# Last sequence routed from a centred projection in turned form; next layer's input normalised in both forms and chosen by mask; middle parts on ScalarE

**Profile.** How to read it: one execution, slowest core, us unless ns; L and a number is a source line. 1 busy time by engine, 2 the same in 40 slices (tenths; PEclk the granted TensorE clock), 3 DMA queues, 4 the chain that set the end, 5 groups by cost and what they waited for, 6 DMA issues and landing times.

```text
span 531.1 us, 9866 instructions; the slowest of 8 cores (527.2 to 531.1 us)
## 1 busy us (share of the span) xinstructions
PE 477.9 (90%) x3178; PEld 156.3 (29%) x3178; DVE 451.3 (85%) x666; ACT 354.7 (67%) x739; POOL 194.5 (37%) x350
## 2 busy tenths in 40 slices
PE   7789999988999999999999999898887966888975
PEld 3122222222332232323223222321222731111533
DVE  5798999987999999999999989899979448884485
ACT  3038887877788878878887777688786121878221
POOL 5827135512643273164328225501145033111123
PEclk9799999999999999999999999999999899799999
DMA  1442320132032103202410320121000005000000
GB/s 40 99 81 80 82 44 21 34 75 46 3 76 45 36 11 77 65 6 70 91 36 7 82 48 22 31 62 44 2 6 9 1 5 116 1 4 3 0 2 20
DMA packets 25698, 21.00 MB, mean 40 GB/s; under 512 B 8296, under 2 KB 23216, under 8 KB 25648
## 3 DMA queue, kind: packets, MB, share of 16 engines
q1 hardware_dynamic: 24688, 19.59, 16.0%
q10 hardware_dynamic: 960, 0.79, 0.7%
HBM read 4.43 MB, written 0.26 MB: 9 GB/s over the span
## 4 chain that ended last, share of the span: by engine, by line
PE 61%; DVE 16%; issue 11%; ACT 6%; POOLq 3%; DMA 2%; POOL 1%; DVEq 0%; SPq 0%; ACTq 0%
PE ps_pv L1184 21%; PE ps_ring L1164 19%; DVE negmax L1383 7%; ACT prob L985 5%; PE ps_s L1168 5%; PE ps_ring L1248 4%; PE ps_ring L1295 2%; PE ps_ring L1237 2%; PE ps_ring L1257 2%; PE ps_ring L1099 2%; DVE stats L1402 1%; PE ps_ring L1206 1%; PE ps_ring L1305 1%; PE ps_pv L1105 1%; POOLq L683 1%
## 5 line engine op out<-in xcount | busy, mean ns | idle before, releaser
L1383 DVE TENSOR_REDUCE negmax<-ps_s 128x2 f32<-128x1024 f32 x288 | 344.9, 1212 | 31.6 <-PE ps_s L1168 26.3
L985 ACT ACTIVATE prob<-ps_ring 128x512 f32<-128x512 f32 x576 | 309.7, 604 | 66.2 <-PE ps_ring L1164 60.5
L1164 PE MATMUL ps_ring<-qkx 64*128 64x512 bf16 x576 | 190.0, 387 | 17.5 <-ACT prob L985 5.9
L1168 PE MATMUL ps_s<-qkx 64*128 64x512 bf16 x576 | 188.3, 390 | 5.6 <-DMA qkx<-parts 3.4
L1184 PE MATMUL ps_pv<-prob,vx 128*32 128x512 f32 (+1 forms) x1248 | 157.1, 579 | 3.7 <-ACT prob L985 1.3
L1164 PEld LDWEIGHTS ps_ring<-qkx 64*128 64x128 bf16 x576 | 42.4, 93 | 184.1 <-issue 86.0
L658 POOL TENSOR_TENSOR negparts<-negmax,one 128x16 bf16<-128x16 f32 (+1 forms) x40 | 10.1, 252 | 190.0 <-DVE negmax L1383 171.8
L1105 PE MATMUL ps_pv<-zeros,identb 128*128 128x512 bf16 x151 | 43.2, 412 | 12.8 <-POOL identb L855 2.6
L1168 PEld LDWEIGHTS ps_s<-qkx 64*128 64x128 bf16 x576 | 40.4, 93 | 14.6 <-DVE negmax L1383 6.5
L995 ACT ACTIVATE negT<-ps_ring 64x128 bf16<-64x128 bf16 (+1 forms) x38 | 10.2, 270 | 44.6 <-PE ps_ring L1206 44.6
L1184 PEld LDWEIGHTS ps_pv<-prob,vx 128*32 128x32 f32 x1248 | 25.5, 108 | 44.6 <-issue 28.8
(11 more groups left out here) (241 smaller groups left out, 438.7 us busy)
## 6 DMA issues: line engine op xcount, KB each, us to landing
qkx<-parts SPq DMA_DIRECT2D x204, 64.0 KB, 2.0
x_before<-in_x SPq DMA_DIRECT2D x8, 256.0 KB, 2.9
qkx<-negT SPq DMA_DIRECT2D x72, 8.0 KB
w_sb<-in_w SPq DMA_DIRECT2D x2, 512.0 KB
qkx<-zeros SPq DMA_DIRECT2D x28, 32.0 KB, 1.9
qkx<-parts ACTq DMA_DIRECT2D x12, 64.0 KB, 2.2
out<-prob SPq DMA_DIRECT2D x2, 128.0 KB, 1.8
raw<-in_wd SPq DMA_DIRECT2D x1, 176.0 KB, 3.2
```

The lines of the kernel that those rows point to most:

```text
L985: sc.activation(prob[:, b % P_RING, hh, :], ps_side[bank], ACT.Exp).then_inc(copied[bank], 1)
L1164: te.matmul(ps_side[bank], kx[slot][rows, h2, P * kt:P * (kt + 1)], qx[slot][rows, h2, :], start=True, stop=True).then_inc(filled[bank], 1)
L1168: last = te.matmul(out, q, k, start=True, stop=True)
L1383: ve.tensor_reduce(negmax[:, unit % 2, u + 1 - PAIR:u + 1], ps_s[pair_place(unit, u)][:], X, ALU.max, negate=True).then_inc(max_done, 1)
```

**Starting point.**

| what | value |
|---|---|
| median of 3 runs | 531.98 us (531.86 to 532.34) |
| the profiled execution's own time | 532.78 us |
| its span, slowest core (core 2) | 531.1 us |
| busy share: TensorE, VectorE, ScalarE, GpSimd | 90%, 85%, 67%, 37% |
| unit 7 without scores of a next unit | about 393 to 409 us |
| turn from unit 7 to unit 8 | about 409 to 441 us: TensorE busy 25.01, VectorE 15.92, ScalarE 5.03 us |
| first maxima of unit 8 begin | 441.26 us |
| weight copies of ScalarE in the turn (`wgu_T`, `wd_T`) | 0.46, 0.46, 0.49 us |

**Reference program.**

```python
x = x + attention0(layernorm(x))            # 8 sequences x 512 tokens x 128, 16 heads of 8
x = x + experts(layernorm(x))               # 8 experts, top 1
x = x + attention1(layernorm(x))
x = x + fp4_mlp(layernorm(x))

# experts(): a token is kept only if its expert has room, counted over all tokens of all sequences
idx  = argmax(layernorm(x) @ Wr + br)
mask = one_hot(idx, E)
pos  = cumsum(mask, axis=0) * mask
mask = mask * (pos < C)                     # C = 8 * 512 / 8
out  = gate * mask_flat * (relu(x @ W1[idx] + b1[idx]) @ W2[idx] + b2[idx])
```

**Change tried.**

- The last counted sequence (unit 7): the projection's output is kept centred in PSUM (weights and bias have their mean taken off, the input as well), once in token rows and once turned. ScalarE squares and sums the rows, GpSimd makes the reciprocal deviation of the sums, and the logits come from the unscaled turned form, scaled afterwards.
- The last four expert groups (`y`, `gated`) move from behind unit 7's projection to steps 69 to 85 of unit 7. Behind them VectorE makes the full sum, its statistics, both normalised forms of the next input (with and without the experts) and their difference; when `taken` is known it picks one form per token.
- The own part of the count is summed ahead of the wait for the tally.
- For unit 8's q and k ScalarE writes the first and the middle part, VectorE the two differences, straight from PSUM; the float copy `qk_f` is not made for this unit. The scale is folded into the weight.
- `wround` is cut in three and, with `wT`, moves from unit 7 and the turn to steps 8 to 33 of unit 8. Of the matmuls on zeros, 12 of 17 go in the turn's first half, and 12 of 16 in its second, ahead of the transposes.

```diff
+PROJECT_LAST = [(94, ("open",)), (100, ("proj",)), (101, ("projT",)), (101, ("square",)), (102, ("deviation",)),
+                (103, ("copyT",))]
...
-ROUTE = [(102, ("stats", 2)), (104, ("ln", 2)), (113, ("xT", 2)), (117, ("logits",)), (119, ("top",)),
-         (121, ("equal",)), (123, ("rank",)), (125, ("argmax",)), (127, ("tally",))]
+ROUTE = [(117, ("logits",)), (119, ("top",)), (121, ("equal",)), (123, ("rank",)), (125, ("argmax",)), (127, ("tally",))]
...
-YSTEP = {(t, a): (5 * U + 52, 6 * U + 12, 6 * U + 48, 6 * U + 52)[2 * t + a] if t < 2 else (LAST - 1) * U + 101
+YSTEP = {(t, a): (5 * U + 52, 6 * U + 12, 6 * U + 48, 6 * U + 52)[2 * t + a] if t < 2 else (LAST - 1) * U + (69, 75, 80, 85)[2 * t + a - 4]
          for t in range(NT) for a in range(2)}
 EXPERTS += [(at, ("y", *n)) for n, at in YSTEP.items()]
-EXPERTS += [(at + (13 if n[0] > 1 else 3), ("gated", *n)) for n, at in YSTEP.items()]
-
+EXPERTS += [(at + 3, ("gated", *n)) for n, at in YSTEP.items()] + [(60, ("centre", 0))]
...
+BOTH = START[LAST - 1] - START[LAST]
 PREPARE_LAST = [
-    (-60, ("count",)), (-59, ("x2",)), (-43, ("stats", 1)), (-42, ("ln", 1)), (-38, ("xT", 1)), (-36, ("k",)),
-    (-35, ("q",)), (-34, ("qsplit",)), (-34, ("ksplit",)), (-31, ("v",)), (-30, ("xb",)), (-32, ("xbc",)),
+    (BOTH + 88, ("full",)), (BOTH + 88, ("stats", 1)), (BOTH + 89, ("ln", 1)), (BOTH + 90, ("forms",)),
+    (-60, ("count",)), (-59, ("choose",)), (-38, ("xT", 1)), (-36, ("k",)), (-35, ("q",)),
+    (-34, ("remain", 1)), (-34, ("remain", 0)), (-34, ("middle", 1)), (-34, ("low", 1)), (-34, ("middle", 0)),
+    (-34, ("low", 0)), (-31, ("v",)), (-30, ("x2",)), (-30, ("xb",)), (-29, ("xbc",)),
...
-WEIGHTS = [(82, ("centre",)), (65, ("wscale",)), (67, ("wval",)), (78, ("wmagic",)), (80, ("wround",)), (103, ("wT", 0)), (118, ("wT", 1)),
-           (122, ("wT", 2))]
+WEIGHTS = [(82, ("centre", 1)), (65, ("wscale",)), (67, ("wval",)), (78, ("wmagic",))]
+WEIGHTS += [(START[LAST] - START[LAST - 1] + at + 8 * n, (kind, n)) for kind, at in (("wround", 8), ("wT", 17))
+            for n in range(3)]
...
-    LAST - 1: [(99, ("warm", 5, "turned")), (112, ("warm", 4, "rstd2")), (114, ("warm", 3, "xn2")),
-               (118, ("warm", 5, "logits"))],
-    LAST: [(-59, ("warm", 7, "count")), (-43, ("warm", 5, "stats1")), (-39, ("warm", 4, "rstd1")),
+    LAST - 1: [(118, ("warm", 5, "logits"))],
+    LAST: [(-59, ("warm", 4, "count")),
...
+                    if kind == "deviation":
+
+                        wait_copied(pool, ("proj",), unit)
+                        gp.tensor_scalar(var_eps[:, 2, :], sumsq[:], 1.0 / D, EPS, ALU.mult, ALU.add)
+                        pool.drain()
+                        gp.tensor_tensor(rstd[:, 2, :], var_eps[:, 2, :], power[:], ALU.pow).then_inc(rstd_ready[2], 1)
...
-                        gp.tensor_tensor(wval, wval, wmagic, ALU.add)
+                        gp.tensor_tensor(wval[:, of], wval[:, of], wmagic[:, of], ALU.add)
                         pool.drain()
-                        gp.tensor_tensor(wval, wval, wmagic, ALU.subtract)
+                        gp.tensor_tensor(wval[:, of], wval[:, of], wmagic[:, of], ALU.subtract)
                         pool.drain()
-                        gp.tensor_tensor(blocks(wgrid, IP), blocks(wval, IP), bcast(wscale[:], BLOCK), ALU.mult)\
-                          .then_inc(w_ready, 1)
+                        gp.tensor_tensor(blocks(wgrid[:, of], IP), blocks(wval[:, of], IP), bcast(wscale[:, of], BLOCK),
+                                         ALU.mult).then_inc(w_ready, 1)
...
+                        of = ("again",) if unit == LAST else ("proj",)
+                        bank = BANK[of, unit]
+                        wait_filled(act, of, unit)
                         for t in range(NT):
-                            last = sc.activation(xg[:, t, :], ps_side[bank][:, P * t:P * (t + 1)], ACT.Square,
-                                                 accum_out=sumsq[:, t:t + 1])
+                            last = sc.activation(squares[:, P * t:P * (t + 1)], ps_side[bank][:, P * t:P * (t + 1)],
+                                                 ACT.Square, accum_out=sumsq[:, t:t + 1])
                         last.then_inc(copied[bank], 1)
...
-                        if unit != OWN:
+                        if OWN < unit < LAST:
...
+                    if kind == "middle":
+                        j = piece[1]
+                        wait_copied(act, ("qk"[j],), unit)
+                        sc.activation(parts[:, 3 * j + 1, :], qk_rest[:, j, :], ACT.Copy).then_inc(parts_ready[j], 1)
...
+                        if unit == LAST - 1:
+                            wait_side_free(step, ("proj",), unit)
+                            te.matmul(ps_side[BANK[("proj",), unit]][:], ident[:],
+                                      xb[unit % 2][:].rearrange("p t d -> p (t d)"), start=True, stop=False)
+                            wait_side_free(step, ("projT",), unit)
+                            for t in range(NT):
+                                te.matmul(ps_side[BANK[("projT",), unit]][:, P * t:P * (t + 1)],
+                                          xb[unit % 2][:, t, :], ident[:], start=(t == 0), stop=False)
...
+                    elif kind == "projT":
+                        te.matmul(ps[:], wo_c[layer][:], oT[:], start=False, stop=True).then_inc(ps_filled, 1)
...
                     if kind == "count":
-
-
-                        pe.wait_ge(tally_ready, 1)
                         for t in range(NT):
                             for of in range(NT):
                                 te.matmul(ps[:, E * t:E * (t + 1)], (upto_here if of <= t else before)[:],
-                                          own_maskb[:, of, :], start=(of == 0), stop=False)
-                            for of in range(NT):
-                                last = te.matmul(ps[:, E * t:E * (t + 1)], onesb[:], tallyb[:, of, :], start=False,
-                                                 stop=(of == NT - 1))
+                                          own_maskb[:, of, :], start=(t == of == 0), stop=False)
+
+                        pe.wait_ge(tally_ready, 1)
+                        for of in range(NT):
+                            last = te.matmul(ps[:, 0:NT * E].rearrange("p (t e) -> p t e", t=NT), onesb[:],
+                                             tallyb[:, of, :].unsqueeze(1).to_broadcast([P, NT, E]),
+                                             start=False, stop=(of == NT - 1))
                         last.then_inc(ps_filled, 1)
...
+                    if kind == "copyT":
+                        wait_filled(dve, ("projT",), unit)
+                        bank = BANK[("projT",), unit]
+                        ve.tensor_copy(xT_routed[:], ps_side[bank][:]).then_inc(copied[bank], 1)
...
+                        elif unit == LAST - 1:
+                            wait_filled(dve, piece, unit)
+
+                            dve.wait_ge(rstd_ready[2], unit + 1)
+                            ve.tensor_tensor(logit, ps[:, 0:NT * E].rearrange("p (t e) -> p t e", t=NT),
+                                             bcast(rstd[:, 2, :], E), ALU.mult)
+                            dve.drain()
+                            ve.tensor_tensor(logit, logit, br_sb[:].unsqueeze(1).to_broadcast([P, NT, E]), ALU.add)\
+                              .then_inc(ps_copied, 1)
...
+                    if kind == "full":
+                        dve.drain()
+                        ve.tensor_tensor(x2[:], x1_own[:], routed[:], ALU.add)
+                    if kind == "forms":
+
+                        dve.wait_ge(xn_ready[2], 1)
+                        for t in range(NT):
+                            ve.tensor_scalar(xg[:, t, :], x1_own[:, t, :], own_norm[:, 0, t:t + 1],
+                                             own_norm[:, 1, t:t + 1], ALU.subtract, ALU.mult)
+                        dve.wait_ge(xn_ready[1], 1)
+                        dve.drain()
+                        ve.tensor_tensor(xc[:], xn[:], xg[:], ALU.subtract)
+                    if kind == "choose":
                         dve.drain()
                         for t in range(NT):
-                            ve.scalar_tensor_tensor(out=x2[:, t, :], in0=routed[:, t, :], scalar=taken[:, t:t + 1],
-                                                    in1=x1_own[:, t, :], op0=ALU.mult, op1=ALU.add)
+                            last = ve.scalar_tensor_tensor(out=xn[:, t, :], in0=xc[:, t, :], scalar=taken[:, t:t + 1],
+                                                           in1=xg[:, t, :], op0=ALU.mult, op1=ALU.add)
+                        last.then_inc(form_chosen, 1)
...
+                    if kind == "remain":
+                        j = piece[1]
+                        bank = BANK[("qk"[j],), unit]
+
+                        dve.wait_ge(parts_ready[j], 3 * unit + 1)
+                        ve.scalar_tensor_tensor(out=qk_rest[:, j, :], in0=ps_side[bank],
```

(79 more changed lines are left out.)

40 lines of the change are left out of this document (25 added, 15 removed).

**Outcome.** New time over old: 1.0078, so slower.

The changed kernel is slower: 537.19 us median against 531.92 us, ratio 1.0078, 95% interval 1.0064 to 1.0093, which is about 4.1 us. The plain median of 537.19 counts one run of 565.79 us in the chip's slower state, and the ratio leaves it out. The forecast was 529.4.

The account below looks back on a forecast made before the run. The prediction took the turn's serial chain, which nothing overlaps, to bound the span. Minus 11 there, plus 6.7 before the turning and plus 1.8 in the last sweep gave about minus 2.5: 529.4 us, between 525.5 and 533.2.

Parts of the forecast that it names:

- The chain from the last PV turning to the first maxima: Turn between the layers: four savings claimed, 4.4, 0.8, 4.2 and 1.7 us, summing to minus 11 us.
- statistics ahead of routing: Projection's end to logits: raw projection and logit matmuls run beside ScalarE's squares and GpSimd's power, 8.2 to 3.8 us, minus 4.4.
- count 0.8: Own-mask counts in the turn come early and a cast goes: minus 0.8 us.
- second normalising: After the masked sum: choosing between two ready forms replaces what lay from 426.20 to 430.43, minus 4.2 us.
- middle parts: Unit 8's q and k: ScalarE makes the middle parts and one read of PSUM goes, minus 1.7 us.
- a projection at full clock: Projection in the turn, read at half clock (2.04 us for eight passes): a possible extra gain of 1 us.
- The expert groups in the tail and VectorE's block: Before the last PV turning: four groups in a busy tail and VectorE's 6.5 us behind them, together plus 6.7 us.
- The weight transposes in the last sweep: Last attention sweep: three weight transposes and their ScalarE copies leave an idle gap for it, plus 1.8 us.
- The strongest way to the other side: Groups stretch the tail fully, VectorE's block wholly behind: 10 us, sweep 3, time 534; slower overall given 0.18.

**Why the prediction was wrong.**

The main cause of the measured outcome is the clock of TensorE in the turn. VectorE's new work behind the last expert group keeps it from turning the last PV result, TensorE has nothing to do for 3.9 us, and then runs a large part of the shortened chain at 1.2 GHz: 6.8 to 13.7 us of 22.1 to 23.9 in seven cores, 20.5 of 27.3 in the slowest. The work that had kept TensorE busy there is gone as well, 12 of 17 and 12 of 16 matmuls on zeros and four expert groups; with it TensorE was busy for 8.66 to 8.85 of the 9 us from 413 to 422 in the kernel before. With 28 matmuls on zeros put into the gaps, and nothing else changed, the kernel went from 1.0078 to 0.9982 of the time before (each against the kernel before, run beside it), 5.1 us, more than the whole loss of 4.1. The Trainium skill says in "TensorE: Matmul & The Clock Gate", section "HAM oscillation — how this bites in real kernels", that a wait between bursts of matmuls can put the array back to half clock, so that the next burst starts cold; the section tells it of waits for DMA, and here the wait is for VectorE. The trace agrees that the fall follows the wait: in the slowest core the granted clock was 1.00 over 3.70 us without a matmul and 0.57 over the 8.30 us behind them. The burst did not start cold there, though: the fall came 1.2 us into it. And the wait is not the whole cause. With it alone filled the clock still fell in seven of eight cores, behind gaps of at most 0.88 us. What was left to gain even at full clock was small, since the work that made the chain short had to be done ahead of it.

Point by point:

- *The chain from the last PV turning to the first maxima would lose 11 us* (statistics ahead of routing 4.4, count 0.8, second normalising 4.2, middle parts 1.7). This is the step that failed. It took the durations of the kernel before, where TensorE ran at full clock in seven of eight cores, with warming matmuls in its gaps, and kept them for a kernel in which the gaps are longer and these matmuls are gone. The change lost 7.6 us in the median core and 3.5 in the slowest. With the gaps filled and the clock at 1.00 the terms are 4.7, 0.4, 4.1 and 1.2, together 10.3: the mechanism and nearly the size were right, at a clock that the kernel did not have. The prediction even counted a projection at full clock as a possible gain of 1 us and gave no price to a fall. That gain was read from the slowest core alone, where the projection took 2.04 us; in core 0 of the same execution it took 1.13 us, so seven cores had nothing to gain there.
- *The expert groups in the tail and VectorE's block would cost 6.7 us before the turning.* Measured 6.8: the tail from the weight maxima to the last PV product grew by 4.0 and the hold-up behind it by 2.8. Right in size. But its second consequence, the idle TensorE behind it, was not followed up. With the block left out altogether the kernel took 0.9957 of the time before, 6.4 us less than the change, of which 3.4 is the hold-up itself.
- *The weight transposes in the last sweep would cost 1.8 us.* From first maxima to the end the kernel takes 2.0 us more; with rounding and transposes put back it takes 0.4 more than before. The size is met, in part by luck, since some of it is clock. In cores whose clock did not fall there, the first part of this sweep grew by 1.1 us (34.76 to 35.84); in cores where it fell for the same length of time before and after, by 1.4 to 2.1. Why a fall costs more there after the change is open.
- *Not seen at all:* 1.6 us in the earlier sweeps. The centring of the first projection's weights was put beside the first unit's scores, where VectorE had only 1.1 us idle in 23, and the six small operations made the kernel 1.0 us late. GpSimd's copies of weights, dearer by the scale, lie where the rest of it, 0.7 us, comes in. With both taken out unit 7 was back at its old time; they were not taken out one by one.
- *The slowest core.* The forecast was made on one core. The eight cores lie within 3.9 us in the kernel before, within 8.0 in the changed kernel and within 2.4 with the gaps filled, and the time is that of the last one.
- *The strongest way to the other side,* a tail stretched by the groups' full length with the block wholly behind it, named 10 us for what measured 6.8, and 3 for the last sweep, which took 2.0 more. The kernel came out slower by another road.

Added up in the median core: 1.6 + 4.0 + 2.8 − 7.6 + 2.0 = 2.8 us, and the rest of the 4.1 to 4.8 between the slowest cores is the spread between cores, with the clock in the chain as its largest part. The forecast had 6.7 − 11 + 1.8 = −2.5. Of the 5.3 us between the two, 1.6 are the earlier sweeps, 2.7 the clock (10.3 less 7.6), 0.7 the terms of the chain at full clock and the rest the small misses of the other two.

What stays open: which of the removed warming matmuls counts. With the long wait alone filled the clock still fell behind the logits in seven of eight cores; with 12 more matmuls spread over the chain it fell in none before the first maxima. The gaps behind the projection, behind the logits and behind the count were filled together, not one by one.

**What to carry to other kernels.**

Work taken off a serial chain on one engine can leave TensorE with longer gaps: before counting its operations at the durations of the old trace, look at what it does in the gaps and whether the change removes it. Work moved ahead of a chain is only free on an engine that is not the next link; here VectorE had to finish 6.5 us of "ready in advance" before it could do 0.7 us that all waited for. And a kernel timed by its slowest core should be read in all its cores, the granted clock beside the span.

**What was not expected of the hardware.**

- Filling alone was worth 5.1 us of the whole kernel: 28 matmuls on zeros, of which 16 took 3.62 us in the long wait and twice four 1.03 and 1.02 us in the shorter ones (core 1).
- The fall is not the same in every core with the same program: after the same idle time the granted clock from 417 to 441 was 0.58 in core 1 and 0.86 in core 0, and their chains took 27.3 and 22.1 us. With the gaps filled it was 1.00 in all, and the eight chains agreed to 0.01 us.
- Short gaps do it too. With the long wait filled TensorE was never idle for more than 0.88 us between the turning and the logits, and the granted clock still fell behind the logits in seven of eight cores. In core 1 TensorE had been busy for 3.05 of the 4.00 us before; with the gaps filled it was busy for 7.58 of 8.00 us there, and the clock stayed at 1.00.
